# Values one slot sooner in a slot-scheduled attention and feed-forward block

### What is the reference?

```python
x = x + jnp.tanh(g_xattn[0]) * _L0_xattn_ref(_layernorm(x, axis=-1), ctx_1024, ctx_1024)
x = x + jnp.tanh(g_ffn[0]) * _L0_ffn_ref(_layernorm(x, axis=-1), w1, b1, w2, b2)
...
w = jnp.einsum('bhnd,bhmd->bhnm', qh, kh) * scale          # 512 x 512 per head
w = w * mask + NEG * (1.0 - mask)                           # |i - j| <= 128
a = jnp.einsum('bhnm,bhmd->bhnd', jax.nn.softmax(w, axis=-1), vh)
...
h = jax.nn.relu(jnp.einsum('bsd,hd->bsh', x, w1) + b1)
out = jnp.einsum('bsh,dh->bsd', float_quantize(h, 4, 3), wq) + bq
```

### What was edited?

PV_LAG goes from 15 to 14 slots behind the scores. All that is placed by it moves with it, one slot sooner in every block: values, row sums (ones), the copy and the transposes of the attention output (slot 16n+30 to 16n+29), the residual, the second normalisation, its transposes (16n+35 to 16n+34), and the whole feed-forward with the loads of its second weights (FFN_AT 53 to 52). Scores, transposed scores, exponentials, selects, the key and query transposes (queries of block n+3 in slot 16n+28) and the conversion of the first weights stay where they are. The whole program has one slot less.

```diff
 EXPT_LAG = ST_LAG + 1
 SELECT_LAG = EXPT_LAG + GRP - 1
-PV_LAG = ST_LAG + 7
+PV_LAG = ST_LAG + 6
 ONES_LAG = PV_LAG + 1
 PICK_AT = HEADS - GRP + ONES_LAG + 2
```

### What did one profiled run look like?

How to read it: one execution, slowest core, us unless ns; L and a number is a source line. 1 busy time by engine, 2 the same in 40 slices (tenths; PEclk the granted TensorE clock), 3 DMA queues, 4 the chain that set the end, 5 groups by cost and what they waited for, 6 DMA issues and landing times.

```text
span 232.2 us, 6688 instructions; the slowest of 8 cores (228.5 to 232.2 us)
## 1 busy us (share of the span) xinstructions
PE 218.6 (94%) x2556; PEld 164.0 (71%) x2556; DVE 147.2 (63%) x463; ACT 155.3 (67%) x422; POOL 91.0 (39%) x145
## 2 busy tenths in 40 slices
PE   5869798899799999999999999999999999999995
PEld 5835355556488888885688888866888885588863
DVE  2898588887856576869996865588757205700004
ACT  3697668687778769986779698886877641133310
POOL 6712858779587547954323203231221110000000
PEclk9999799999979999999999999999999999999999
DMA  6969858627743662544113200001100000110002
GB/s 125 229 118 232 226 141 211 200 93 224 224 144 97 200 179 81 134 106 125 48 45 71 71 3 3 0 3 45 48 1 3 4 0 0 48 45 3 0 0 90
DMA packets 12335, 21.01 MB, mean 91 GB/s; under 512 B 2256, under 2 KB 2512, under 8 KB 12304
## 3 DMA queue, kind: packets, MB, share of 16 engines
q1 hardware_dynamic: 12304, 20.60, 32.9%
HBM read 13.38 MB, written 2.10 MB: 67 GB/s over the span
## 4 chain that ended last, share of the span: by engine, by line
PE 82%; DVE 8%; issue 2%; ACT 2%; DMA 2%; POOL 2%; SPq 1%; POOLq 0%; DVEq 0%
PE f_bank L961 36%; PE f_bank L980 10%; PE o_bank L1008 9%; PE t_bank L1067 8%; PE s_bank L1113 6%; PE f_bank L1035 3%; PE m_bank L940 3%; DVE masked L814 2%; DMA keys<-packed_k 2%; PE m_bank L916 2%; PE f_bank L1026 1%; PE t_bank L1026 1%; PE f_bank L989 1%; SPq L424 1%; DVE packed_q L737 1%
## 5 line engine op out<-in xcount | busy, mean ns | idle before, releaser
L814 DVE CUSTOM_DVE_ANT_0 masked<-s_bank,mask 128x256 f32<-128x256 f32 (+1 forms) x128 | 61.5, 486 | 21.0 <-PE s_bank L1113 18.9
L629 ACT ACTIVATE probs_t<-t_bank 128x256 f32<-128x256 f32 (+1 forms) x128 | 54.9, 436 | 8.9 <-PE t_bank L1067 8.1
L515 POOL TENSOR_SCALAR_AFFINE_SELECT probs_t<-probs_t 128x512 f32<-128x512 f32 x48 | 31.8, 677 | 70.3 <-ACT probs_t L629 70.3
L599 ACT ACTIVATE hq<-f_bank,b_sb 128x256 fp8e4<-128x256 f32 x64 | 30.5, 476 | 34.4 <-PE f_bank L961 34.2
L647 ACT ACTIVATE masked<-masked,nbias 128x256 f32<-128x256 f32 (+1 forms) x80 | 44.6, 557 | 0.5 <-DVE nbias L814 0.4
L1113 PE MATMUL s_bank<-keys,queries 96*128 96x256 f16 (+1 forms) x128 | 39.0, 305 | 6.0 <-DVE keys L687 2.3
L1067 PE MATMUL t_bank<-queries,keys 128*128 128x128 f16 x320 | 39.5, 222 | 0.4 <-ACT queries L633 0.4
L961 PE MATMUL f_bank<-xt_hi,w_hi 128*128 128x256 f16 x256 | 38.4, 273 | 0.1
L961 PE MATMUL f_bank<-xt_hi,w_lo 128*128 128x256 f16 x256 | 38.4, 273 | 0.0
L961 PE MATMUL f_bank<-xt_lo,w_hi 128*128 128x256 f16 x256 | 38.4, 272 | 0.0
L1067 PEld LDWEIGHTS t_bank<-queries,keys 128*128 128x128 f16 x320 | 24.0, 98 | 14.7 <-issue 6.1
(11 more groups left out here) (120 smaller groups left out, 282.8 us busy)
## 6 DMA issues: line engine op xcount, KB each, us to landing
w_raw<-in_L_ffn_w SPq DMA_DIRECT2D x16, 256.0 KB, 3.7
y<-in_L_ffn_w SPq DMA_DIRECT2D x16, 256.0 KB, 3.1
x<-in_x SPq DMA_DIRECT2D x8, 256.0 KB, 4.4
ctx_sb<-in_ctx SPq DMA_DIRECT2D x8, 256.0 KB, 4.2
queries<-packed_q SPq DMA_DIRECT2D x14, 128.0 KB, 2.4
out_y<-y SPq DMA_DIRECT2D x7, 256.0 KB, 2.0
keys<-packed_k SPq DMA_DIRECT2D x12, 128.0 KB, 2.9
queries<-packed_q SPq DMA_DIRECT2D x14, 64.0 KB, 2.2
```

The costliest lines, as they stand in the source:

```text
L515: nc.gpsimd.affine_select(out=corner, in_=corner, compare_op=ALU.is_ge, fill=0.0, base=0, pattern=[[0, GRP], [-1 if before else 1, P]], ch ...
L599: nc.scalar.activation(hq[:, f, s % 2, :], f_bank[(f + 1) % 2][:, 0:HALF * P], ACT.Relu, bias=b1_sb[:, f:f + 1], saturate=False).then_inc( ...
L629: nc.scalar.activation(probs_t[:, u % PROBS, h % GRP, 0:width * P], tile[:, 0:width * P], ACT.Exp, scale=SCALE).then_inc(expt_done, 1)
L814: nc.vector.tensor_tensor_reduce(masked[:, m % 3, 0:width * P], tile[:, 0:width * P], mask[:, col:col + width * P], scale, BIG, ALU.add, A ...
```

### How fast was the old version?

| | before |
|---|---|
| median of 3 runs | 233.05 us (232.85 to 236.06) |
| profiled execution: its time | 233.89 us |
| profiled execution: span of the slowest core (core 1) | 232.2 us |
| spans of the 8 cores | 228.5 to 232.2 us |
| granted clock of the 8 cores, mean | 0.984 to 1.000 |
| TensorE busy | 218.6 us, 94% |
| ScalarE busy | 155.3 us, 67% |
| VectorE busy | 147.2 us, 63% |
| GpSimd busy | 91.0 us, 39% |
| TensorE's share of the chain that ended last | 82% |

### What happened to the run time?

Change in run time: +2.5%.

The changed kernel took 239.64 us (median of 4 runs, 238.84 to 242.0) against 232.97 us for the kernel before: ratio 1.0249, 95% interval 1.0192 to 1.0305. It is slower; whether by more than 2% the interval leaves open. The profiled execution took 239.56 us with a slowest core of 237.8 us (core 3), and all eight cores take longer: 235.8 to 237.8 us, against 228.5 to 232.2 us before. The granted clock is no part of it: the median of the cores is 0.993 in both.

The account below looks back on a forecast made before the run. TensorE and VectorE were taken to nearly fill the slots before the feed-forward, TensorE alone to set the pace after. Terms of +0.4 + 1.2 - 0.1 = +1.5 us at most, taken as +1.0, gave 234.0 us (232.6 to 235.8).

Parts of the forecast that it names:

- collision in m_bank: Slot 29's output transposes wait for VectorE's query copy: 0.8 us in block 0 (half counted), 0.3 in blocks 1 to 4.
- the sum: All terms of the forecast added up: +0.4 + 1.2 - 0.1 = +1.5 us at most.
- Selects on GpSimd lose a slot of lead: Selects on GpSimd have one slot less of lead, put at nothing to a few tenths of a us.
- Cutting a slot gives back 0.1 us at most: One lead-in slot less, before the feed-forward, can return only TensorE's idle time in it: about 0.06 us, 0.1 at most.
- The upper end allows for the granted clock: The range's top, 235.8 us, allows for a clock not 1.00 in every stretch that can move with new idle time.
- the whole change (+1.0): Net slowdown forecast, +1.0 us, taken from +1.5 at most because some is absorbed where slots are uneven.

### Why was the prediction wrong?

The prediction said 234.0 us (232.6 to 235.8), with 92% on "within 2%". The kernel took 239.64 us. The main cause of the outcome is that the change moved the transposes for the feed-forward (xT), the second norm and the feed-forward against work that it left where it was, in ScalarE's and GpSimd's order. Three edits undo that: xT's copies one slot later, the reciprocal standard deviation of the second norm (rstd) ahead of the selects, and six weight conversions a slot sooner. With them the changed kernel took 233.12 us, 1.0018 of the kernel before, while the same three edits on the kernel before changed nothing (0.9979). On cores with a granted clock of 0.999 or more the kernel before took 229.0 us, the changed one 235.7 and the one with the three edits 230.1: they give back 5.6 of 6.7 us.

- **The change adds a collision in m_bank, +0.8 us in block 0 (half counted) and 0.3 us a block after.** The mechanism (output transposes that wait until VectorE has copied the query transposes out of the same bank) is there, and it was over-sized. In block 0 the copy had ended at 37.23 us, 0.05 us before the weight load at 37.28, and TensorE lost 0.04 us at most, as in block 1; in block 2 the copy was over 0.5 us ahead. In blocks 3 and 4 the transposes started 0.29 and 0.18 us later than before the change (0.50 for 0.22 us and 0.29 for 0.11 us, start to start), and what follows them 0.06 us more. The weight load came 0.05 us behind the end of the copy, where 0.1 us was counted. That is 0.7 us in all where the sum had 1.6, and it is still in the kernel that took 233.12 us.
- **The step that failed: that this collision was the sum of what is added.** I looked at one bank and at TensorE's order, and took the other engines as following. ScalarE's order was not gone through. There the copy of xT moved from behind the exponential of slot 16n+34 to ahead of it, in the slot where the keys are split. In block 2 ScalarE stood idle 0.99 us for TensorE, then had 2.4 us of work (89.88 to 92.25) before the exponential that frees a bank of transposed scores, and TensorE waited 0.64 us for that; in blocks 0 and 1 it waited 0.93 and 0.95 us. With the two copies alone a slot later the kernel took 236.54 us: ratio 1.0171 in place of 1.0249.
- **Selects on GpSimd lose a slot of lead, nothing to a few tenths.** This was under-sized for the early slots: TensorE's excess (the time from each matmul's start to the next one's, less the lower quartile of its kind in the kernel before) in slots 16 to 31 rose from 6.5 to 7.7 us in every kernel with the values sooner, and 0.8 us of its waits name the selects; what the rest of the 1.2 us is was not taken apart. This 1.2 us stays in the repaired kernel, as does another 1.2 us in slots 54 to 126 (12.8 against 11.6 us), about half of it the collision; on cores with a granted clock of 1.000 it has back 0.3 us around the start of the feed-forward (3.0 against 3.3 us), and 0.2 and 0.5 us in slots 32 to 47 and after the last scores.
- **GpSimd's other work was not priced at all.** rstd now came in the same slot as the selects and behind them, so the norm was late for xT (a wait of up to 1.6 us, against 0.8 before), and the last weight conversion was late for the last tile of the first layer (1.2 us in one wait). Putting rstd first took the ratio from 1.0171 to 1.0127, within the intervals of the two, and the wait for the norm from 1.3 to 0.5 us; the earlier conversions took the ratio from 1.0127 to 1.0018, which is clear.
- **Cutting a slot gives back 0.1 us at most.** Nothing measured speaks against it, and no run shows it by itself.
- **The upper end allows for the granted clock.** It played no part: the median of the cores was 0.993 before and after.

The three steps are of different size. On cores with a granted clock of 0.999 or more the copies give back 3.0 us (235.7 to 232.7), rstd 1.2 (to 231.5) and the conversions 1.4 (to 230.1). TensorE's excess (medians of the eight cores: 46.7, 42.8, 42.0 and 40.4 us) says much the same: 3.9, 0.8 and 1.6 us. The ratios, which fall by 0.8, 0.4 and 1.1 points, give the conversions more; they compare slowest cores, and in two of the seven runs with the copies and rstd alone that core had a granted clock of 0.978.

What is left, 1.1 us at equal clock, is the size that the prediction gave the whole change (+1.0). That is in part luck: the collision makes up 0.7 us of it where 1.6 was counted, the early loss beside the selects 1.2 where next to nothing was, and about 1 us comes back elsewhere.

Undoing halves of the change did not find this. With only the values sooner the kernel took 237.59 us, and with only xT and the feed-forward put back 237.58 us, because the values and sums had also been what TensorE did while ScalarE copied xT; parting them opened waits for the exponentials of 2.5 and 2.7 us in all. That these waits come from the missing matmuls is read from the traces and has no run of its own.

Two rules of the Trainium skill, on the page "Perfetto Trace Analysis", bear on this. Its section "Tensor Engine Instruction (MATMUL, LD_WEIGHTS)" says that ScalarE, VectorE and GpSimd work strictly first in, first out. The trace agrees: ScalarE sat idle 0.99 us at the copy of xT while scores written at 88.30 us were ready for it, and took them at 92.25. Its section "Identifying the Most-Contended Engine" says that matmul busy time is no good measure of how near TensorE is to its limit. The trace agrees here too: TensorE's busy time went from 218.6 to 221.6 us, while its excess between starts grew by 7.0 us.

### What carries over to other kernels?

In a schedule where every engine walks the same slots in order, a shift of one offset is a change of order on each engine: list, for each moved instruction that waits on another engine, what now stands behind it in its own queue and who needs that, on all engines and not just the one that sets the pace. Where a stage moves as a block, look for the fixed work it now shares a slot with, and for the work that used to cover its waits. And to tell such a loss apart, repair the suspected places and put the same repairs on the old kernel as a control; undoing half of the shift makes a third schedule with waits of its own. Where the steps are of one or two microseconds, compare cores at the same granted clock, since the slowest core of a run may be the one with the least.

### What did the runs show of the hardware?

The values and sums use weights of 32 columns (128*32 in the rows), all other matmuls here 128. Each time TensorE goes back from 32 columns to 128, the next weight load starts 0.20 us after the end of the last one, and later only where it waits for something: 55 times a core, in every kernel here. Going to 32 columns costs something as well, 0.17 us behind f32 transposes of 128 columns and 0.10 to 0.21 behind 16-bit matmuls where nothing is waited for. Going from f32 to 16 bits is not what does it: behind the f32 transposes of xT the next 16-bit load starts with no idle time. Lines of the kernel after, core 1:

```profile
37.87 0.16 PEld L1008 LDWEIGHTS o_bank<-probs_t,ctx_sb 128*32 128x32 f32 x8 [0.17 <-issue]
...
89.18 0.42 PEld L940 LDWEIGHTS m_bank<-ident,norm 128*128 128x128 f32 x4 [0.34 <-issue]
89.57 0.42 PEld L961 LDWEIGHTS f_bank<-xt_hi,w_lo 128*128 128x128 bf16 x4
90.20 0.38 PEld L1008 LDWEIGHTS o_bank<-probs_t,ctx_sb 128*32 128x32 f32 x16 [0.21 <-issue]
...
90.78 0.11 PEld L1067 LDWEIGHTS t_bank<-queries,keys 128*128 128x128 f16 x2 [0.20 <-issue]
```

It is the same before and after, so it is no part of the loss. What it costs in time was not measured: no run changes how often it happens.
